# Shared down product of token tiles 6 and 7 moved from the last expert group to the second, with all gathers ahead of all returns

**Profile.** One profiled execution on the slowest core, in us unless ns is written; L12 is line 12 of the kernel. 1 busy time (PEld: TensorE's weight loads), 2 busy tenths in 40 slices (PEclk: granted clock), 3 DMA queues, 4 the chain that ended last, 5 costly groups with the idle time before them and its releaser, 6 DMA issues.

```text
span 149.9 us, 2747 instructions
## 1 busy us (share of the span) xinstructions
PE 142.2 (95%) x915; PEld 103.0 (69%) x915; DVE 112.2 (75%) x394; ACT 65.2 (44%) x173; POOL 48.6 (32%) x71
## 2 busy tenths in 40 slices
PE   7879799999999999999999999999999999999982
PEld 7846547648666677579888888865666665688861
DVE  2749889988998649869984994335877788597993
ACT  3142763278343542874995992022443332330000
POOL 7500000729923000000300003777777777500000
PEclk9999999999999999999999999999999999999999
DMA  3999999999999999800200300455442212158994
GB/s 98 286 376 378 412 422 395 359 348 348 349 349 349 349 349 348 287 14 4 80 0 0 118 4 4 118 116 119 113 125 61 81 39 83 60 149 329 407 360 162
DMA packets 22080, 31.28 MB, mean 209 GB/s; under 512 B 2065, under 2 KB 18231, under 8 KB 22066
## 3 DMA queue, kind: packets, MB, share of 16 engines
q1 hardware_dynamic: 20642, 27.71, 54.4%
q0 software_dynamic: 1424, 3.39, 8.6%
HBM read 23.65 MB, written 8.13 MB: 212 GB/s over the span
## 4 chain that ended last, share of the span: by engine, by line
PE 58%; DVE 16%; DMA 11%; SPq 4%; issue 4%; ACT 3%; POOL 1%; POOLq 0%; DVEq 0%
PE bank L1638 8%; PE bank L1445 7%; PE score_pair L1497 6%; DMA w_sb<-results 6%; PE score_pair L1423 4%; PE score_pair L1419 4%; DMA w_sb<-in_L_wmod_dram 4%; PE bank L1497 4%; PE bank L1295 3%; PE bank L1660 3%; PE score_pair L1295 3%; PE bank L1432 2%; PE score_pair L1622 2%; PE score_pair L1445 2%; SPq L420 2%
## 5 line engine op out<-in xcount | busy, mean ns | idle before, releaser
L500 POOL DMA_INDIRECT arena<-token_rows,gather_idx x16 | 16.0, 1002 | 10.3 <-DVE gather_idx L1046 5.7
L1638 PE MATMUL bank<-w_sb,arena 128*64 128x256 f32 x128 | 17.0, 387 | 0.0
L1445 PE MATMUL bank<-arena 128*128 128x256 f32 x56 | 13.7, 382 | 0.2 <-ACT arena L602 0.2
L473 POOL TENSOR_TENSOR base<-aT,mod 128x256 f32<-128x256 f32 x8 | 5.8, 725 | 24.0 <-DVE aT L857 20.3
L509 POOL DMA_INDIRECT results<-arena,res_idx x11 | 11.2, 1019 | 3.4 <-issue 2.7
L1638 PEld LDWEIGHTS bank<-w_sb,arena 128*64 128x64 f32 x128 | 8.4, 136 | 5.2 <-issue 2.1
L1445 PEld LDWEIGHTS bank<-arena 128*128 128x128 f32 x56 | 10.1, 190 | 2.3 <-issue 1.3
L593 ACT ACTIVATE prob<-score_pair,nmax 128x128 f32<-128x128 f32 (+7 forms) x8 | 5.9, 742 | 11.6 <-DVE nmax L930 11.5
L1423 PE MATMUL score_pair<-arena 128*128 128x512 f32 (+3 forms) x24 | 10.1, 504 | 0.0
L1419 PE MATMUL score_pair<-arena 128*128 128x512 f32 (+3 forms) x24 | 9.8, 490 | 0.0
L488 POOL DMA_INDIRECT first_row<-results,first_idx x1 | 1.2, 1246 | 23.6 <-DVE rows L956 23.6
(11 more groups left out here) (223 smaller groups left out, 332.7 us busy)
## 6 DMA issues: line engine op xcount, KB each, us to landing
w_sb<-in_L_ffn_w_dram SPq DMA_DIRECT2D x12, 1024.0 KB, 12.5
results<-prob SPq DMA_DIRECT2D x1, 4096.0 KB, 16.0
w_sb<-results SPq DMA_DIRECT2D x6, 512.0 KB, 6.9
token_rows<-rows SPq DMA_DIRECT2D x8, 144.0 KB
xin<-in_L_attn_x_dram SPq DMA_DIRECT2D x4, 256.0 KB, 6.1
w_sb<-in_L_wmod_dram SPq DMA_DIRECT2D x1, 1024.0 KB, 9.0
out_dram<-base SPq DMA_DIRECT2D x8, 128.0 KB, 2.8
w_sb<-in_L_attn_qkv_dram SPq DMA_DIRECT2D x1, 768.0 KB, 6.9
```

What stands on the lines that cost most here:

```text
L500: nc.gpsimd.indirect_dma_start(out=slot_in[:, r, :], out_offset=None, in_=rows_d, in_offset=bass.IndirectOffsetOnAxis(ap=gather_idx[:, r:r ...
L1445: last = t.matmul(PV_BANK[i][:, 0:H], probT[:, i % 2, j, :], vo[:, j, :], start=(j == 0), stop=(j == i))
L1638: last = t.matmul(bank[4 + g % 2][CAP * side:CAP * side + CAP, 2 * F * r:2 * F * r + 2 * F], slotT[:, k, CAP * e:CAP * e + CAP], w13_sb[:, ...
```

**Old kernel.**

| what | before |
|---|---|
| time, median of 3 runs | 151.91 us (151.43 to 153.76) |
| the profiled execution's own time | 151.66 us |
| its span | 149.9 us |
| TensorE (PE) busy | 142.2 us, 95% of the span |
| VectorE (DVE) busy | 112.2 us, 75% |
| ScalarE (ACT) busy | 65.2 us, 44% |
| GpSimd (POOL) busy | 48.6 us, 32% |
| granted TensorE clock | 1.0 of full |

**Computes.**

```python
flat_e = topk_idx.reshape(-1)
oh = jax.nn.one_hot(flat_e, E, dtype=jnp.int32)
pos = (jnp.cumsum(oh, axis=0) * oh).sum(-1) - 1
keep = pos < CAP
slot = jnp.where(keep, pos, CAP)
buf = jnp.zeros((E, CAP, H), x.dtype).at[flat_e, slot].set(x_rep, mode='drop')
h = jax.nn.silu(jnp.einsum('ech,ehf->ecf', buf, w1)) * jnp.einsum('ech,ehf->ecf', buf, w3)
ob = jnp.einsum('ecf,efh->ech', h, w2)
y = ob[flat_e, jnp.minimum(slot, CAP - 1)]
y = jnp.where(keep[:, None], y, 0.0)
out = (y.reshape(n, K, H) * topk_w[:, :, None]).sum(1)
shared = jax.nn.silu(x @ shared_gate) * (x @ shared_up) @ shared_down
return x + gb * (out + shared)
```

**Patch.** Part 3 of the shared down product (token tiles 6 and 7) and its addition to `base` move from the last expert group to group 1. Part 2 takes part 3's place around the last `turn_hid`. Parts 1 and 3 get other PSUM banks, the waits move accordingly. The first group's `turn_hid` and `expert_down` come later in TensorE's order, and ScalarE's and VectorE's orders follow. On GpSimd the returns begin after all 16 gathers and no more after 14.

```diff
--- before.py
+++ after.py
@@ -330,7 +330,7 @@
         SH_ORDER = [(0, 0, 0), (0, 0, 1), (0, 1, 0), (0, 1, 1), (1, 0, 0), (1, 0, 1), (1, 1, 0), (1, 1, 1)]
         SH_COUNT = {key: n + 1 for n, key in enumerate(SH_ORDER)}
         SH_BANK = {key: bank[b] for key, b in zip(SH_ORDER, (0, 6, 2, 3, 1, 4, 5, 0))}
-        SHD_BANK = [bank[b] for b in (6, 2, 1, 0)]
+        SHD_BANK = [bank[b] for b in (6, 3, 1, 7)]
         SHD_ORDER = [0, 1, 3, 2]
         SUM_ORDER = [0, 1, 2, 4, 6, 3, 5, 7]
         STORE_ORDER = [0, 1, 2, 4, 3, 6, 5, 7]
@@ -511,7 +511,7 @@
                         in_=ob[g % 4][:, (r % 2) * H:(r % 2 + 1) * H], in_offset=None,
                         bounds_check=last_result, oob_is_err=False).then_inc(returned[g % 4], 16)
 
-            AHEAD = 6
+            AHEAD = 7
             for g in range(EGROUPS):
                 gather(g)
                 if g == AHEAD:
@@ -752,7 +752,7 @@
 
             slot_evac(0)
             for g in range(EGROUPS):
-                if g >= 1:
+                if g >= 2:
                     hid_evac(g - 1)
                 if g + 1 < EGROUPS:
                     slot_evac(g + 1)
@@ -761,6 +761,8 @@
                     act.wait_ge(hid_done, g - 1)
                 a.activation(act_h[:, g % 2], bank[4 + g % 2][:, :].rearrange("p (r w f) -> p r w f", r=2, w=2)[:, :, 0, :],
                              ACT.Silu).then_inc(silu_done, 1)
+                if g == 1:
+                    hid_evac(0)
             act.wait_ge(ob_done, BACK + 1)
             a.copy(first_parts[:, 0], first_back).then_inc(first_parted, 1)
             hid_evac(EGROUPS - 1)
@@ -1211,13 +1213,14 @@
             slot_evac(0)
             for g in range(EGROUPS - 1):
                 slot_evac(g + 1)
-                if g == 0:
-                    shared_add(1)
                 expert_hid(g)
                 scores_of_slots(g)
                 if g == 0:
                     score_sums()
+                    shared_add(1)
                 else:
+                    if g == 1:
+                        shared_add(3)
                     expert_evac(g - 1)
                 if 1 <= g < 5:
                     back_map(2 * g - 2)
@@ -1230,10 +1233,9 @@
             expert_hid(EGROUPS - 1)
             first_rest_of(1)
             first_rest_of(2)
+            shared_add(2)
             expert_evac(EGROUPS - 1)
-            shared_add(3)
             last_rest_of(1)
-            shared_add(2)
             last_rest_of(2)
             dve.wait_ge(base_done, NB)
             dve.wait_ge(scale_done, 1)
@@ -1645,7 +1647,7 @@
                 pe.wait_ge(hid_done, g + 1)
                 if g >= 2:
                     pe.wait_ge(hidT_done, g - 1)
-                elif g == 0:
+                elif g == 1:
                     pe.wait_ge(base_done, 2)
                 for r in range(2):
                     last = t.transpose(bank[2 + g % 2][:, P * r:P * r + P], hid[:, g % 2, r, :], ident[:, :])
@@ -1655,6 +1657,8 @@
                 pe.wait_ge(hidT_done, g + 1)
                 if g >= 2:
                     pe.wait_ge(ob_done, 2 * g - 2)
+                elif g == 1:
+                    pe.wait_ge(base_done, 3)
                 for r in range(2):
                     for side in range(2):
                         last = t.matmul(bank[6 + g % 2][CAP * side:CAP * side + CAP, H * r:H * r + H],
@@ -1666,24 +1670,28 @@
             shared_down(1, (0,))
             for g in range(EGROUPS - 1):
                 expert_up(g, 0)
-                if g >= 1:
+                if g == 2:
+                    expert_down(0)
+                if g >= 2:
                     turn_hid(g - 1)
                 turn_slots(g + 1)
                 expert_up(g, 1)
-                if g >= 1:
+                if g == 0:
+                    shared_down(1, (1,))
+                elif g == 1:
+                    turn_hid(0)
+                    shared_down(3)
+                else:
                     expert_down(g - 1)
-                else:
-                    shared_down(1, (1,))
             last_g = EGROUPS - 1
             turn_hid(last_g - 1)
             expert_up(last_g, 0)
             expert_down(last_g - 1)
             expert_up(last_g, 1)
-            shared_down(3, (0,))
+            shared_down(2, (0,))
             turn_hid(last_g)
-            shared_down(3, (1,))
+            shared_down(2, (1,))
             expert_down(last_g)
-            shared_down(2)
 
             def return_first(i):
```

**After the run.** The kernel now needs 1.2% more time.

| | before | after |
|---|---|---|
| time, median | 151.92 us (151.07 to 153.76) | 153.74 us (152.81 to 155.25) |
| ratio after to before | | 1.0124, 95% interval 1.0080 to 1.0168 |
| profiled execution's own time | 151.66 us | 152.34 us |
| its span | 149.9 us | 150.6 us |

The kernel became slower by 1.24%, that is 1.9 us (151.92 x 0.0124; by the interval 1.2 to 2.6 us). It is less than 2%, so by this document's measure the two kernels count as the same, but the difference is clear of the noise. The profiled execution of the kernel after happened to be faster than its median by 1.4 us, so the two traces are not compared by their ends. They are compared from a common point, the first turn of the gathered slots on TensorE, where the expert stage starts: 97.63 us before and 97.29 us after. Everything ahead of that point is the same program in both.

A forecast was written before the change was run, and what follows sets the result against it. The prediction took the last returns and the result loads behind them as the bound: a slip of 1.73 - 0.2, about 1.5 us, partly absorbed by GpSimd, left 151.91 + 1.0 = 152.9 us, range 151.4 to 154.2 us.

The forecast's parts named there:

- That the last returns set the end: At the kernel's end, result loads start only once the thirteenth return lands, 2.64 us after its start at 128.60 us.
- The slip of groups 2 to 7: On TensorE, eight added matmuls of 1.73 us less a removed wait of 0.2 us delay these groups about 1.5 us.
- the wait that went: On TensorE, the wait between eight up matmuls and the next turn, removed by the change, about 0.2 us.
- What GpSimd hides: GpSimd's queue absorbs part of the 1.5 us delay, so return 10 starts only 1.0 to 1.1 us late.
- strongest rival: Idle TensorE time in groups 0 to 2 absorbs more product, delay stays below 0.6 us, 151.6 us; no separate chance given.
- That return 12, the last, adds nothing: On GpSimd, it is ready at 129.1 us, about when the returns ahead are issued, so no further delay.
- That the loads slip as a whole by what the returns slip: At the end, the result loads are limited by their bytes and move together, 1.0 us later.
- That the order of all gathers ahead of the returns is neutral: On GpSimd, 16 gathers and 13 returns are the same work reordered; alone, return 10 would again start at 125.96 us.
- That the lighter tail is worth little: Product removed from TensorE's tail gains little, as the tail waits for late loads and last-group parts; no size given.
- The sum: For the whole kernel, 151.91 us plus 1.0 us gives 152.9 us; chance 0.88 of staying within 2%.

**Why the prediction was right, and where it fell short.**

The main cause of the loss is the moved part of the shared down product, eight matmuls. It stands ahead of groups 2 to 7 on TensorE, so every later expert result is late. With them the last returns are late, and only behind the last return do the loads of the results start. Most of the loss comes through these loads. In the traces the part takes 1.82 us from start to start, and the last return starts 1.49 us later from the start of the expert stage (32.46 us against 30.97 us). With this part alone put back into the tail the kernel took 151.54 us beside 151.66 us of the kernel before, a ratio of 0.9987 (0.9949 to 1.0025), and the last return was on time again (30.83 us). With the new order on GpSimd and the new order of groups 0 and 1 kept, the loss is gone, so neither of them makes it.

- **That the last returns set the end.** The forecast read this from the chain of waits, and it held for most of the loss. Leaving out the last return of the kernel after, which gives one return back and leaves the work on TensorE and VectorE as late as it was, took 0.88 of the 1.24% away. Holding up the last three returns of the kernel before by fills on GpSimd, 1.17 us in the trace, made it slower by 0.71% (0.32 to 1.10%), 1.1 us; but VectorE was slower while the fills ran, and the last group's parts came 0.53 us late, so this test is the weaker of the two.
- **The slip of groups 2 to 7, forecast as 1.73 - 0.2, about 1.5 us.** This is a term that was too small: the traces show 1.87 us. The part took 1.82 us in its new place and not 1.73 us; the wait that went was worth 0.17 us, as forecast; and 0.22 us came on top that the forecast had no term for, because the neighbours of the other products changed. A product's cost here depends on what stands next to it: eight up matmuls are followed after 0.92 us where the down product comes next, and after 0.96 to 1.01 us where a turn does.
- **What GpSimd hides, forecast as 0.4 to 0.5 us (and as 0.6 us where the forecast names its strongest rival).** The mechanism was right, the size too high. Return 10, the eleventh of the 13, had been ready before GpSimd came to it; after the change GpSimd sat idle 1.24 us for it. It started 1.55 us late out of a slip of 1.87 us, so about 0.3 us was hidden, and the forecast of 1.0 to 1.1 us late was 0.5 us short.
- **That return 12, the last, adds nothing.** Right: the last three returns start 1.35 and 1.29 us apart before and 1.29 us apart after, and the last is 1.49 us late.
- **That the loads slip as a whole by what the returns slip.** The two traces do not bear out the size: the last load landed 1.0 us later from the start of the expert stage (48.55 us against 47.54 us), behind a return that started 1.49 us later. The last return itself landed in 2.43 us and not in 2.64 us. One pair of executions does not size this, since the last load took from 8.66 to 10.30 us in the four executions whose chain of waits runs through it.
- **That the order of all gathers ahead of the returns is neutral.** Right: alone in the kernel before it measured 0.9998 (0.9965 to 1.0030).
- **That the lighter tail is worth little.** Right. The room became 1.66 us of idle TensorE, since the last group's result, for which it waits there, was late by the same slip. The forecast treated this only as a gain that fails to come. It is also a second path of nearly the same length. With the last return left out the chain of waits ran over those late parts and VectorE's additions, and 0.36% (0.13 to 0.60%) of slowdown stayed, 0.20 us of which may be the return's own lateness. It ran over them also in one execution (152.20 us) of the kernel after with the old order on GpSimd and all 13 returns.
- **The sum.** Forecast was 152.9 us, 1.0 us slower than before. Measured was 153.74 us, within the range of 151.4 to 154.2 us, and slower by 1.9 us (1.2 to 2.6 us). So the forecast had the mechanism and the side, and about half of the size: its slip was 0.3 to 0.4 us too small, and it let GpSimd hide 0.1 to 0.2 us too much. The 1.49 us by which the returns are late lie inside the measured interval; whether the other 0.4 us is the second path or noise was not settled. The rival, that idle time of TensorE in groups 0 to 2 takes the product up, fell: the slip was the whole length of the part and a little more.

**What to carry to other kernels.**

Work taken from the end of an engine's queue and put ahead of a pipeline delays everything behind it by its full length where the engine has no idle time to take it up; here the part took 1.82 us and the groups behind it slipped 1.87 us. Before moving it, find the last product that the end waits for. What stands ahead of that product delays the end. What stands behind it can be free while the engine would wait there anyway, as the same part was in the tail here (151.54 us beside 151.66 us). Before reading a test that holds one engine up with extra work, look in its trace for what else was held up with it. When two traces differ in a stretch that the change doesn't touch, compare both from a common point inside the program and leave the size of the effect to the repeated runs.

**What the runs showed of the hardware.**

- One profiled execution is a poor measure of a difference of 1%. The last load of the results took 8.66 us from issue to landing in the kernel after, and 10.30 us in the kernel with the product back, although the returns of the latter were 1.6 us earlier; so that profiled execution ended later (152.83 us) than the one of the kernel after (152.34 us), while its median is the lower one (151.54 us against 153.74 us). The load's length varies between executions and was not traced to a cause.
- Each of the 16 gathers and 13 returns occupies GpSimd for 0.98 to 1.19 us in the two traces, and where the next one is ready it starts about 0.30 us after it: the 29 of them form a queue of about 1.3 us per entry. The Trainium skill, "Perfetto Trace Analysis", section "DMA Instruction — SWDGE (GPSIMD)", says that such a record ends when the descriptors are written and not when the data has moved. The trace after agrees in that the last return's record is 0.98 us long and the data landed 2.43 us after its start; when the descriptors were written, no row shows.
- VectorE was slower while GpSimd filled tiles. A run of four VectorE instructions (128x128 each, to 16 bits) took 1.83 us from 125.84 us on, while GpSimd filled four tiles from 125.85 to 127.14 us, and 0.86 us in the same place without the fills. One of the four took 1.38 us, where the median is 0.28 us. This is one execution, and that the fills are the cause was not tested by itself.
- The granted TensorE clock was 1.0 of full in both profiled executions, so no part of the difference is the clock's.
